# One-expert layers of a two-block transformer: tokens scattered to their slots instead of gathered, shared product moved from GpSimd to VectorE

### What is the reference?

```python
def _L1_ffn_ref(hidden_states, ln_w, ln_b, router_w, gate_w, up_w, down_w, sh_gate, sh_up, sh_down):
    # H = 128, I = 256, E = 8
    normed = _layernorm(hidden_states, ln_w, ln_b)
    xf = normed.reshape(-1, h)
    logits = xf @ router_w
    top_idx = jnp.argmax(logits, axis=-1)
    top_score = jax.nn.sigmoid(jnp.max(logits, axis=-1))
    def body(acc, ew):
        g, u, d, e = ew
        w = jnp.where(top_idx == e, top_score, 0.0)[:, None]
        xe = xf * w
        hmid = jax.nn.silu(xe @ g) * (xe @ u)
        return (acc + hmid @ d, None)
    routed, _ = jax.lax.scan(body, jnp.zeros_like(xf), (gate_w, up_w, down_w, jnp.arange(E)))
    shared = jax.nn.silu(xf @ sh_gate) * (xf @ sh_up) @ sh_down
    return hidden_states + (routed + shared).reshape(b, s, h)
```

### Which lines change?

In one-expert layers the scaled tokens are scattered from SBUF straight into DRAM at their slots (16 indirect DMAs of a token tile each), over rows that were filled with zeros, and slot tiles are then loaded plainly, four to a DMA, into two halves of a buffer. This needs only `slot`, not the permutation, whose `target` is still used by the result scatters. The shared product is done by VectorE, its eight pieces laid between the steps that build the permutation. TensorE ranks the tokens after piece 1 of the shared up product instead of piece 2.

```diff
+                pool.memset(zeros[:, :, :], 0.0).then_inc(zeroed, 1)
                 norm.gpsimd(pool)
-                for q in range(CHUNKS * NB):
-                    ...
-                    pool.tensor_tensor(sh_hid[0:fn, s % 2, k, :], sh_lin[0:fn, q % 2, :], sh_sil[0:fn, q % 2, :],
-                                       ALU.mult).then_inc(sh_mul, 1)
-            pool.wait_ge(index_ready, 2)
-            pool.wait_ge(xs_stored, 16 * CHUNKS)
+                pool.wait_ge(filled, 16 * (SLOT_TILES // UNROLL))
+                pool.wait_ge(slot_ready, 1)
+                for t in range(TILES):
+                    pool.wait_ge(xs_done, t // TPC + 1)
+                    pool.indirect_dma_start(tokens.ap(), bass.IndirectOffsetOnAxis(ap=slot_u[:, t:t + 1], axis=0),
+                                            xs[:, t, :], None).then_inc(placed, 16)
+            pool.wait_ge(index_ready, 1 if top1 else 2)
...
-            for k in range(UNROLL):
+            for k in range(0 if top1 else UNROLL):
                 gather(k)
             for k in range(SLOT_TILES):
-                if k + UNROLL < SLOT_TILES:
+                if not top1 and k + UNROLL < SLOT_TILES:
                     gather(k + UNROLL)
                 scatter(k)
```

```diff
# plain DMAs
+            if top1:
+                sp.wait_ge(zeroed, 1)
+                for n in range(SLOT_TILES // UNROLL):
+                    sp.dma_start(tv[:, n * UNROLL:(n + 1) * UNROLL, :], zeros[:, :, :]).then_inc(filled, 16)
+                sp.wait_ge(placed, 16 * PAIRS)
+                for g in range(SLOT_TILES // GROUP):
+                    if g >= 2:
+                        sp.wait_ge(tile_loaded[g % 2], 16 * (g // 2))
+                        sp.wait_ge(xg_turned, GROUP * (g - 1))
+                    half = slice(g % 2 * GROUP, (g % 2 + 1) * GROUP)
+                    sp.dma_start(xg2[:, half, :], tv[:, g * GROUP:(g + 1) * GROUP, :]).then_inc(tile_loaded[g % 2], 16)
+                    if g >= 2:
+                        free_results((g - 2) * GROUP, (g - 1) * GROUP)
+                free_results(SLOT_TILES - 2 * GROUP, SLOT_TILES)
```

```diff
# TensorE
-                    if q == NB:
+                    if q == 1:
                         count_and_rank()
...
-                    pe.wait_ge(gathered[t % UNROLL], it * 16 + 16 * (t // UNROLL + 1))
+                    if top1:
+                        g = t // GROUP
+                        pe.wait_ge(tile_loaded[g % 2], it * 16 + 16 * (g // 2 + 1))
# VectorE, behind the slots
+            def shared_product(q):
+                ...
+                if s >= 2:
+                    dve.wait_ge(sh_down, s - 1)
+                dve.wait_ge(sh_silu, q + 1)
+                dve.tensor_tensor(sh_hid[0:fn, s % 2, k, :], sh_lin[0:fn, q % 2, :], sh_sil[0:fn, q % 2, :],
+                                  ALU.mult).then_inc(sh_mul, 1)
+            if top1:
+                dve.tensor_copy(slot_u[:, :], slot[:, :]).then_inc(slot_ready, 1)
+            shared_product(0)
+            shared_product(1)
             link(dve.tensor_tensor(from_tile[:, :, :], ...
             link(dve.tensor_reduce(col[:, :], ...
+            shared_product(2)
             link(dve.scalar_tensor_tensor(row[:, :], ...
             link(dve.tensor_tensor(in_tile[:, :, :], ...
+            shared_product(3)
             dve.tensor_scalar(pair_id[:, :, 0, :], ...
             dve.tensor_tensor(pair_id[:, :, 1, :], ...
+            shared_product(4)
             for s in range(PAIRS):
+                if s == PAIRS // 2:
+                    shared_product(5)
                 ins = dve.tensor_scalar(at_row[:, s, :], iota_b[:, :], row[:, s:s + 1], None, ALU.is_equal)
             ins.then_inc(perm_ready, 1)
+            shared_product(6)
+            shared_product(7)
```

More of the change, by code:

```diff
@@ L522, in moe_layer @@
         source, target = (c.sb(tag + n, [P, SLOT_TILES], U32) for n in ("source", "target"))
-        tokens = nc.dram_tensor(tag + "tokens", [TOKENS, D], F32)
+        tokens = nc.dram_tensor(tag + "tokens", [SLOT_TILES * P if top1 else TOKENS, D], F32)
         results = nc.dram_tensor(tag + "results", [SPARE + SLOT_TILES * P, D], F32)
@@ L535, in moe_layer @@
             sh_lin, sh_y = c.sb(tag + "sh_linear", [P, 2, CH]), c.sb(tag + "sh_y", [P, TOKENS])
+            slot_u, zeros = c.sb(tag + "slot_u", [P, PAIRS], U32), c.sb(tag + "zeros", [P, UNROLL, D])
+            zeroed, filled, slot_ready, placed = (c.sem(tag + n) for n in ("zeroed", "filled", "slot_ready", "placed"))
+            GROUP = UNROLL // 2
+            tile_loaded = [c.sem(tag + f"tile_loaded{i}") for i in range(2)]
+            xg2 = c.sb(tag + "xg_tiles", [P, UNROLL, D])
             sh_loaded, sh_up, sh_silu, sh_mul, sh_down, sh_read, sh_added = (
@@ L578, in _, with free_results @@
             tv = tokens.ap().rearrange("(t p) d -> p t d", p=P)
-            for i in range(CHUNKS):
+            def free_results(first, end):
+                for k in range(first, end):
+                    sp.wait_ge(scattered[k % UNROLL], 16 * (k // UNROLL + 1))
+                    sp.sem_inc(y_free[k % UNROLL], 1)
+            if top1:
[12 more added lines that the diff above has]
+                free_results(SLOT_TILES - 2 * GROUP, SLOT_TILES)
+            for i in range(0 if top1 else CHUNKS):
                 sp.wait_ge(xs_done if top1 else norm.xn_done, i + 1)
@@ L582, in _ @@
                 sp.dma_start(tv[:, cut, :], xs[:, cut, :]).then_inc(xs_stored, 16)
[L583 to L586, removed]
+            if not top1:
+                with sp.Fori(0, SLOT_TILES // UNROLL) as it:
+                    for u in range(UNROLL):
+                        sp.wait_ge(scattered[u], it * 16 + 16)
+                        sp.sem_inc(y_free[u], 1)
             rv = results.ap()[0:SPARE, :].rearrange("(k t p) d -> p k t d", p=P, k=top_k)
@@ L598, in _ @@
             if top1:
+                pool.memset(zeros[:, :, :], 0.0).then_inc(zeroed, 1)
                 norm.gpsimd(pool)
-                for q in range(CHUNKS * NB):
[L602 to L606, removed]
-                    pool.tensor_tensor(sh_hid[0:fn, s % 2, k, :], sh_lin[0:fn, q % 2, :], sh_sil[0:fn, q % 2, :],
-                                       ALU.mult).then_inc(sh_mul, 1)
-            pool.wait_ge(index_ready, 2)
-            pool.wait_ge(xs_stored, 16 * CHUNKS)
+                pool.wait_ge(filled, 16 * (SLOT_TILES // UNROLL))
[5 more added lines that the diff above has]
+            pool.wait_ge(index_ready, 1 if top1 else 2)
+            if not top1:
+                pool.wait_ge(xs_stored, 16 * CHUNKS)
             def gather(k):
@@ L702, in step @@
                     t = k + 1
-                    pe.wait_ge(gathered[t % UNROLL], it * 16 + 16 * (t // UNROLL + 1))
+                    if top1:
+                        g = t // GROUP
+                        pe.wait_ge(tile_loaded[g % 2], it * 16 + 16 * (g // 2 + 1))
+                    else:
+                        pe.wait_ge(gathered[t % UNROLL], it * 16 + 16 * (t // UNROLL + 1))
                     if t >= 1:
                         pe.wait_ge(xgT_done, base + t)
-                    pe.transpose(x_bank[:, 0:P], xg[t % UNROLL][:, :], c.ident[:, :]).then_inc(xg_turned, 1)
+                    tile = xg2[:, t % UNROLL, :] if top1 else xg[t % UNROLL][:, :]
+                    pe.transpose(x_bank[:, 0:P], tile, c.ident[:, :]).then_inc(xg_turned, 1)
                 if 0 <= k < SLOT_TILES:
@@ L868, in _ @@
                 link(dve.tensor_reduce(slot[:, k * TILES:(k + 1) * TILES], t8[2 + k][:, :, :], AX.X, ALU.add))
+            def shared_product(q):
+                if not top1:
+                    return
+                s, k = q // NB, q % NB
+                fn = blocks[k][1]
+                if s >= 2:
[7 more added lines that the diff above has]
+            shared_product(1)
             edges = C["of_tile"][:, 0:SLOT_TILES + 1]
@@ L896, in _ @@
                 link(dve.tensor_tensor(full[:, :], full[:, :], wrap[:, :], ALU.add))
-            dve.tensor_scalar(source[:, :], full[:, :], -float(P), 0.0, ALU.add, ALU.max).then_inc(index_ready, 1)
+            if not top1:
+                dve.tensor_scalar(source[:, :], full[:, :], -float(P), 0.0, ALU.add, ALU.max).then_inc(index_ready, 1)
             if top1:
```

### What does the profiler show before the change?

One profiled execution on the slowest core, in us unless ns is written; L12 is line 12 of the kernel. 1 busy time (PEld: TensorE's weight loads), 2 busy tenths in 40 slices (PEclk: granted clock), 3 DMA queues, 4 the chain that ended last, 5 costly groups with the idle time before them and its releaser, 6 DMA issues. The chain is left out here.

```text
span 1414.2 us, 21991 instructions
## 1 busy us (share of the span) xinstructions
PE 1119.9 (79%) x6014; PEld 761.2 (54%) x6015; DVE 734.8 (52%) x2363; ACT 684.1 (48%) x1978; POOL 482.8 (34%) x622
## 2 busy tenths in 40 slices
PE   5648992699999999339983687839999999996784
PEld 2526771455555554327762555625666666664563
DVE  5682226546666653662226773255555555565622
ACT  4323441357777775114432433326666766661431
POOL 0007762111111111027750046623333333333573
PEclk9668996559999999559995869959999999996897
DMA  4401113000000000401112021120000000002113
GB/s 135 157 1 47 50 43 110 0 1 1 1 0 0 0 1 0 157 15 49 48 46 61 33 102 39 47 97 1 1 2 1 1 1 1 1 1 105 45 51 84
DMA packets 42375, 54.40 MB, mean 38 GB/s; under 512 B 7072, under 2 KB 36224, under 8 KB 41136
## 3 DMA queue, kind: packets, MB, share of 16 engines
q1 hardware_dynamic: 34096, 36.54, 7.7%
q0 software_dynamic: 8192, 16.79, 4.6%
HBM read 39.65 MB, written 13.66 MB: 38 GB/s over the span
## 5 line engine op out<-in xcount | busy, mean ns | idle before, releaser
L914 DVE TENSOR_TENSOR moe_hidden<-bank,moe_silu 128x352 f32<-128x352 f32 (+1 forms) x128 | 62.4, 487 | 251.4 <-ACT moe_silu L780 251.4
L1646 POOL TENSOR_SCALAR rel_prob<-rel_prob,rel_rz 128x256 f32<-128x256 f32 x256 | 119.2, 478 | 208.0 <-DVE rel_rz L1792 207.9
L715 PE MATMUL bank<-moe_wu,moe_xgT 128*128 x512 | 176.0, 468 | 1.0 <-DVE moe_hidden L914 0.9
L615 POOL DMA_INDIRECT moe_xg<-moe_tokens,moe_source x128 | 125.5, 981 | 150.1 <-DVE moe_source L897 112.3
L1753 ACT ACTIVATE rel_prob<-rel_prob,rel_nmax 128x256 f32<-128x256 f32 x256 | 127.1, 499 | 86.3 <-DVE rel_nmax L1785 86.3
L621 POOL DMA_INDIRECT moe_results<-moe_y,moe_target x128 | 125.7, 982 | 73.3 <-DVE moe_y L920 55.6
L1296 PE MATMUL bank<-foc_prob,foc_v 128*32 128x256 f32 x512 | 138.0, 397 | 1.7 <-ACT foc_prob L1369 1.7
L1450 DVE TENSOR_REDUCE foc_nmax<-bank 128x2 f32<-128x512 f32 x128 | 88.5, 691 | 92.7 <-PE bank L1265 88.2
L248 PE MATMUL bank<-identity,stream_n 128*128 128x128 f32 x128 | 34.5, 430 | 127.5 <-DVE stream_n L207 73.8
L1376 ACT ACTIVATE foc_junk<-bank,foc_nmax 128x256 f32<-128x256 f32 x256 | 118.3, 470 | 34.3 <-DVE foc_nmax L1450 33.8
L1785 DVE CUSTOM_DVE_ANT_0 rel_prob<-bank,rel_bias 128x256 f32<-128x256 f32 x256 | 93.3, 421 | 57.3 <-PE bank L1697 57.3
(11 more groups left out here) (304 smaller groups left out, 2295.1 us busy)
## 6 DMA issues: line engine op xcount, KB each, us to landing
moe_back<-moe_results SPq DMA_DIRECT2D x24, 256.0 KB, 4.2
moe_wu<-in_ffn_up SPq DMA_DIRECT2D x2, 2816.0 KB, 10.2
moe_wu<-in_ffn_up SPq DMA_DIRECT2D x2, 2048.0 KB, 8.3
rel_flip<-rel_table SPq DMA_DIRECT2D x1, 3072.0 KB, 10.3
moe_wd<-in_ffn_down SPq DMA_DIRECT2D x2, 1536.0 KB, 14.5
moe_tokens<-stream_n SPq DMA_DIRECT2D x8, 256.0 KB, 8.4
moe_xg<-moe_tokens,moe_source POOLq DMA_INDIRECT x128, 2.6
moe_results<-moe_y,moe_target POOLq DMA_INDIRECT x128, 2.3
```

The costliest lines, as they stand in the source:

```text
L615: pool.indirect_dma_start(xg[k % UNROLL][:, :], None, tokens.ap(), bass.IndirectOffsetOnAxis(ap=source[:, k:k + 1], axis=0)).then_inc(gath ...
L715: ins = pe.matmul(c.bank[2 * half + t % 2][:, 0:F], xgT[t % 2][:, :], w, start=True, stop=True)
L1646: ins = pool.tensor_scalar(part, part, rz[:, k % PRING, j, t:t + 1], 1.0, ALU.mult, ALU.mult)
```

### What were the times without the change?

| | |
|---|---|
| device time, median of 3 (lowest, highest) | 1412.77 us (1410.18, 1425.5) |
| profiled execution, its own time | 1416.0 us |
| its span | 1414.2 us |
| busy: PE, DVE, ACT, POOL | 1119.9, 734.8, 684.1, 482.8 us |
| the two stretches from the scaled tokens to the last result scatter | 832.6 to 923 us, 1307.8 to 1399 us |
| `moe_xs` product on DVE, 128x512 f32, one | 0.69 us |
| shared product on POOL (L607), 128x512 f32, one, x16 | 1.27 us |
| result scatter (L621), issue to landing, median | 2.3 us |
| gather (L615), issue to landing, median | 2.6 us |

### What happened to the run time?

Run time went up by 1.2%.

The changed kernel takes 1437.85 us (median of 20, 1422.63 to 1444.7) against 1424.91 us (median of 20 executions of the kernel before, the three from before the prediction among them; 1409.57 to 1431.58, and one of 4472.75, without which the median is 1424.32). The ratio is 1.0117, 95% interval [1.0086, 1.0148]: slower by 12 to 21 us. Single executions of either kernel are spread over 22 us; the fastest of each are 13.1 us apart, and so are the slowest (4472.75 left out). The two profiled executions differ by 24.0 us of span, and half of that lies in the focal layer (a layer with softmax, ahead of the sixth), which the change does not touch: from its first to its last softmax piece 271.7 us before, 284.4 after, and its TensorE was granted the higher clock later.

What follows compares the result with a forecast made beforehand. The 16 scatters, landing and load bound the loop's start, matmuls the loop itself: 7.5 us later less 2.3 given back, net +5 a layer, +10 over two layers. Predicted 1423 us, range 1410 to 1434.

Steps and rivals of the forecast that it cites:

- the loop gives back 2.3 us a layer: Loop of a one-expert layer: matmuls set the pace, so GpSimd freed of gathers gives only 23 x 0.1 us.
- the sum: Per one-expert layer: loop start some 7.5 us later, less 2.3 from the loop; net +5, +10 in all.
- The old path: Before the loop: from the slots through permutation, target and source to the first gather; slots end 1318.45, first up product 1337.16.
- The slots come sooner: Before the loop: slots ready 3.5 us earlier, about 1.9 from shared products leaving GpSimd and 1.6 from ranking earlier.
- The scatters' cost: On the path before the loop: 16 scatters at 1.24 us, nine of them 0.4 more beside VectorE products, 23.4 in all.
- The start of the loop: First up product near 1344.7, some 7.5 us later, after slots, scatters 23.4, landing 1.3, load 3.5 and transposes 1.
- The shared product's move: Shared product moved from GpSimd to VectorE: permutation and shared product end before the loop's new start.

### Why was the prediction off, and where it held?

The prediction was 1423 us with a range of 1410 to 1434, some 10 us (0.7%) slower, with a chance of 0.35 for slower by over 1%. The changed kernel took 1437.85, slower by 1.17% [0.86, 1.48] than a kernel before that itself took 1424.91 in 20 executions. The direction was right, the time lies above the range. Two things failed: the step by which the loop gives back 2.3 us a layer, and the level of the kernel before from which the sum started.

**The main cause.** The changed kernel cannot load a slot tile before every one of 16 token scatters has landed, and GpSimd issues them one after the other, 1.35 us each, once the slots are known. With half of the scatters left out the two layers took 18.5 us less and the kernel was as fast as before (ratio 0.998 [0.993, 1.002]). The old path (the shared expert's last product, then the permutation's matmul, the index and the first gather) was shorter: the loop's first up matmul came 31.7 and 32.3 us after the logits before, 38.0 and 37.7 after, in the two layers.

**The old path: misread, at no cost to the sum.** The prediction had the path before the loop run from the slots through the permutation to the first gather. In the trace of the kernel before it ran through the shared expert: the permutation's matmul stood in TensorE's order behind the last shared down product, and began 1.9 us after its inputs were ready, in both layers. The sum held all the same, since it went from the time of the slots along the new path, which does begin there, and compared its end with the measured start of the old loop. But the misreading hid that slots that come sooner gain nothing as long as the gathers stay.

**The slots come sooner: right.** 3.5 us were forecast, from a ranking one product earlier and from short VectorE steps no longer held up by GpSimd's products; 3.8 and 4.1 were measured. A 128x8 subtract that had taken 1.27 us, beside a GpSimd product of the same length, took 0.17 without one. The Trainium skill, SBUF — State Buffer, § Who interferes with whom, says that a VectorE instruction with two SBUF inputs contends with a GpSimd instruction that reads SBUF; this pair shows it.

**The scatters' cost: mechanism right, size somewhat over.** 23.4 us were forecast for 16, nine of them slowed by VectorE, 3.6 in all; 21.6 were measured, some 1.6 over what sixteen unslowed ones would take. With the shared product on GpSimd ahead of the scatters, and so little of VectorE's work beside them, they took 20.4 us. In both layers the same five were slow, 1.35, 1.42, 1.07, 1.10 and 1.41 us in the last: each began while a VectorE product was running. One that began 0.15 us before such a product took 0.97, like most others. The start of the loop was forecast 7.5 us later and came 6.3 and 5.4 later.

**The loop gives back 2.3 us a layer: wrong.** This step read the pace without gathers (2.29 us) from two of the last steps of the kernel before, and credited the difference of 0.1 us to the gathers. But the changed kernel, which has no gather in any step, has 2.31 us between the same two and 2.48 on average: the short steps belong to the end of the loop, not to missing gathers. The loop did not shorten: 56.8 and 56.9 us before, 57.7 and 57.5 after. TensorE sets its step, with two register loads of the expert number, 0.30 us each and 0.15 for the address. With a fixed expert the changed loop fell to 39.3 and 39.2 us. That GpSimd's work was no cost is not the whole of it, though: with a fixed expert and the gathers kept, the loop took 50.7 and 50.4 us, its later part without a gap on GpSimd at 2.57 us a tile. Before the change two engines had nearly the same rate, TensorE 2.45 us and GpSimd 2.57 with eight gathers in hand, and the change relieved the one whose relief alone gives nothing.

**The sum.** Forecast +5.2 a layer, measured +7.3 and +5.5 in the traces: two errors, a start over-forecast by 1.2 and 2.1 us and a gain of 2.3 us that did not come, partly cancelled. That the difference came out near the forecast is in part luck. The shared product's move was taken as hidden, and behind the scatters it is: with half of them left out the product was on VectorE too, and the last addition came 5.7 us sooner than before in the two layers. With the gathers kept, the move and the early ranking alone made the layers 3.9 us longer and the kernel slower by 0.5% [0.0, 0.9]; the scatters then add the other 8.9 of the 12.8. This split holds for that order of the two halves only.

**The level.** The range was set around 1412.77, the median of three executions, which fell low: 20 executions of the same kernel have a median 12 us higher. This, more than the missed gain, put the time outside the range: 10 us were forecast as the difference and 12.9 came out between the medians, and 1412.77 + 12.9 = 1425.7 lies inside. A layer that no kernel here touches took between 266.5 and 284.4 us from its first to its last softmax piece in the seven profiled executions, and its length goes with the clock granted to TensorE. In all seven it begins at 0.50 of 2.4 GHz, with TensorE busy, and ends at the full clock. The full clock came between 300 and 310 us in the shortest, between 310 and 320 in the kernel before (271.7 us), and between 340 and 350 in the changed kernel (284.4).

**What stays open.** Why the full clock comes sooner in one execution and later in another was not found. It is not the scatters alone: with a fixed expert and the gathers kept, that layer also took 284.4 us. The two layers account for 12.8 us in one pair of traces, and the fastest and the slowest executions of the two kernels are 13.1 apart each. That nothing beyond the two layers adds to the interval of 12 to 21 us is likely by this, but not shown.

### What carries over to other kernels?

A stream of gathers that can start with the first index and stay ahead of its consumer costs its first latency; a scatter of everything before anything is read costs its whole issue time, here 16 x 1.35 us and a landing and a load. Before such a swap, read from the chain of waits what the first gather really waits for: here it was the shared expert, and not the slots. Before relieving an engine, compare what each engine needs for one step: where two are within a few per cent, relieving one gives little (nothing for the gathers here, 6 us of 57 for the register loads), and both together gave 18. Idle time marked as issue can understate what the loads in an engine's queue cost (0.46 us read, 0.8 gained here): count them in the queue and multiply. And a handful of executions is no level where single ones are spread over 22 us: forecast the difference, and take the level from more of them.

### What did the runs show of the hardware?

- A load of one number from SBUF into a register of TensorE's queue took 0.30 us, and the arithmetic behind it 0.15; taking two of each, and four pieces of arithmetic of 0.05 us, out of a step of 2.5 us made it 1.64, 1.7 on average over the loop.
- An indirect DMA of 128 rows of 512 bytes holds GpSimd 0.94 to 0.97 us and 0.30 of issue, gather or scatter alike, up to 1.42 and 0.30 where it began during a VectorE product of two SBUF operands. A scatter lands 2.3 us after its issue, a gather 2.6.
- A product of 128x512 float32 from SBUF takes GpSimd 1.27 us and VectorE 0.69. The Trainium skill, GPSIMD Engine Reference, § Key points, has VectorE about twice as fast for elementwise work; here it is 1.8 times.
- A VectorE multiplication of 128x384 bf16 that had taken 1.34 us beside a GpSimd product took 0.32 without one.
